# State space rows: token sums, turns, bias, residuals and scaled states rearranged between two expert layers

## What was changed

The waits for the last scatters and the eight loads of expert outputs move from the end of the first expert layer's block into the state space block. The expert outputs of pieces 6 and 7 are added by TensorE (identity products into two banks). The turns are done as 12, 4, 0, 0 instead of 7, 2, 3, 4, the later ones over two banks. The bias of the projection becomes one bf16 product of a matrix of ones with rows that hold the bias split into three bf16 pieces. Kernel matrix 4 is loaded into the room of the first pieces once six pieces are summed. The output has four buffers instead of two. The residual is made by VectorE alone: pieces 0 to 2 ahead of the state transposes, 3 to 7 behind the scaled states; before, GpSimd made pieces 0 to 3. The first quarter of the scaled states is made as two eighths.

```diff
+    def add_outputs(pe, s, out):
+        pe.wait_ge(got[s], 16)
+        for k in range(2):
+            ins = nc.tensor.matmul(out.rearrange("p (j c) -> p j c", j=4), w.ident[:], halves(s)[:, k], start=k == 0, stop=k == 1)
+        ins.then_inc(outputs_summed, 1)
+
-    def combine(dve, s):
+    def combine(dve, s, both=None):
...
-        link(v.tensor_tensor(a0, a0, a1, ALU.add))
-        link(v.tensor_tensor(a0, a0, w.gate[:, 1, s // 2:s // 2 + 1, :].to_broadcast([P, 4, C]), ALU.mult))
+        src = a0
+        if s in SUMMED:
+            dve.wait_ge(outputs_summed, s - SUMMED[0] + 1)
+            src = both.rearrange("p (j c) -> p j c", j=4)
+        else:
+            link(v.tensor_tensor(a0, a0, a1, ALU.add))
+        link(v.tensor_tensor(a0, src, w.gate[:, 1, s // 2:s // 2 + 1, :].to_broadcast([P, 4, C]), ALU.mult))
...
@@ layer_phase, sync
-                for u in range(UN):
-                    sp.wait_ge(w.y_out[layer][u], 16 * len(range(u, NTILE, UN)))
                 if layer == 0:
                     sp.wait_ge(experts.sh_added, NB)
-                    for s in range(2 * NB):
-                        w.first.load(sp, s)
                 else:
+                    for u in range(UN):
+                        sp.wait_ge(w.y_out[layer][u], 16 * len(range(u, NTILE, UN)))
                     combined.sync(sp)
...
@@ s4_core
-        tz = low + [matrix(vflat, (2 + u) * CI * P) for u in range(2)] + low[0:2]
+        tz = low + [matrix(w.room, 0)] + [matrix(vflat, (2 + u) * CI * P) for u in range(2)] + low[0:1]
...
-        EARLY, ON_POOL = 2, 4
+        EARLY = 3
+        PIECES = [(0, GI), (GI, GI)] + [(k * NG // 4, NG // 4) for k in range(1, 4)]
...
-        TURNED = [0, 7, 9, 12, 2 * NI]
+        TURNED = [0, 12, 2 * NI, 2 * NI, 2 * NI]
+        turn_bank = lambda k: bank[:, 4 + (k % 4 if k < NI else k % 2), :]
+        sum_bank = lambda s: bank[:, s, :]
...
@@ sync
+                for u in range(UN):
+                    sp.wait_ge(w.y_out[0][u], 16 * len(range(u, NTILE, UN)))
+                for s in range(2 * NB):
+                    w.first.load(sp, s)
                 for n in range(4):
                     matrix_in(n)
+                sp.wait_ge(x_done, 6)
+                matrix_in(4)
                 sp.wait_ge(s_ps, NI)
-                for n in (4, 5):
+                for n in (5, 6):
                     matrix_in(n)
-                for n in (6, 7):
-                    sp.wait_ge(t_ps, n - 5)
-                    matrix_in(n)
+                sp.wait_ge(t_ps, 1)
+                matrix_in(7)
                 for n in range(NI):
                     sp.wait_ge(y_out, n + 1)
...
-                    sp.dma_start(dst, yl[n % 2]).then_inc(y_st[n % 2], 16)
+                    sp.dma_start(dst, yl[n % 4]).then_inc(y_st[n % 4], 16)
...
@@ vector
+                b_link = Chain(dve, b_step)
+                b_link(v.tensor_copy(piece[0], inb[:]))
+                b_link(v.tensor_tensor(rest[0], inb[:], piece[0], ALU.subtract))
+                b_link(v.tensor_copy(piece[1], rest[0]))
+                v.tensor_tensor(rest[1], rest[0], piece[1], ALU.subtract)
...
+                v.scalar_tensor_tensor(out=inb_rows[:], in0=rest[1], scalar=m.ident[:, 2:3], in1=piece[2], op0=ALU.mult,
+                                       op1=ALU.add).then_inc(inb_set, 1)
...
-                        combine(dve, 2 * b + 2)
+                        combine(dve, 2 * b + 2, sum_bank(6))
                     shifts(b)
                     if b + 1 < NB:
-                        combine(dve, 2 * b + 3)
+                        combine(dve, 2 * b + 3, sum_bank(7))
...
+                for s in range(EARLY):
+                    residual(s)
+                    into_x(s)
                 for n in range(NI):
                     states_out(n)
...
-                PIECE = NG // 4
-                for k in range(4):
-                    gs = slice(k * PIECE, (k + 1) * PIECE)
+                dve.wait_ge(t_ps, 5)
+                for first, PIECE in PIECES:
+                    gs = slice(first, first + PIECE)
...
-                for s in range(ON_POOL, 2 * NB):
+                for s in range(EARLY, 2 * NB):
                     residual(s)
                     ins = into_x(s)
...
@@ gpsimd
-                link = Chain(pool, x_added)
-                pool.wait_ge(modr_set, 1)
-                for s in range(ON_POOL):
...
@@ tensor
-                    nc.tensor.matmul(out.rearrange("p (j c) -> p j c", j=4), m.ident[:],
-                                     inb[:].rearrange("p (o c) -> p o c", o=1).to_broadcast([P, 4, C]), start=True, stop=False, skip_group_check=True)
+                    if s == 0:
+                        pe.wait_ge(inb_set, 1)
+                    nc.tensor.matmul(out.rearrange("p (j c) -> p j c", j=4), w.onesb[:],
+                                     inb_rows[:].rearrange("p (o c) -> p o c", o=1).to_broadcast([P, 4, C]), start=True, stop=False, skip_group_check=True)
...
-                        after(pe, turn_out, k - 3)
+                        after(pe, turn_out, k - 3 if k < NI + 2 else k - 1)
...
-                    pe.wait_ge(hc_done, n // 2 + 1)
+                    pe.wait_ge(hc_done, n + 1 if n < 2 else n // 2 + 2)
...
                 for b in range(NB):
+                    if b == 1:
+                        pe.wait_ge(turn_out, NI)
+                        for s in w.first.summed:
+                            w.first.add_outputs(pe, s, sum_bank(s))
                     transpose(2 * b)
                     transpose(2 * b + 1)
```

More of the change, by code:

```diff
@@ L2313, in powers @@
         sp.dma_start(w.powr4[:, :, gs, :], d.powers[:, :, gs, :]).then_inc(w.p_in, 16)
-    def combine(dve, s):
+    outputs_summed = sem("outputs_summed")
+    SUMMED = (6, 7)
+    halves = lambda s: gat[s].rearrange("p (j k c) -> p k j c", k=2, c=C)
+    def add_outputs(pe, s, out):
[4 more added lines that the diff above has]
+    def combine(dve, s, both=None):
         v = nc.vector
@@ L2330, in first_sum @@
     made.load, made.combine, made.statistics, made.x_done, made.var_done = load, combine, statistics, x_done, var_done
-    made.powers = powers
+    made.powers, made.add_outputs, made.summed = powers, add_outputs, SUMMED
     return made
@@ L2714, in s4_core @@
         hT = [hflat[:, u * ST:(u + 1) * ST] for u in range(2)]
-        yl = [x.rearrange("p (g l) -> p g l", g=GI) for x in (q.rearrange("p k g a b -> p (k g a b)"), y_odd)]
+        late = [flat[:, CI * P + u * ST:CI * P + (u + 1) * ST] for u in range(2)]
+        yl = [x.rearrange("p (g l) -> p g l", g=GI) for x in (q.rearrange("p k g a b -> p (k g a b)"), y_odd, *late)]
+        sflat = s_all[:].rearrange("p t g a b -> p (t g a b)")
+        rest = [sflat[:, u * C:(u + 1) * C] for u in range(2)]
+        piece = [sflat[:, (2 + u) * C:(3 + u) * C].bitcast(BF16)[:, 0:C] for u in range(3)]
+        inb_rows = sb("inb_rows", [P, C], BF16)
         i_step, r_step = sem("i_step"), sem("r_step4")
-        EARLY, ON_POOL = 2, 4
+        EARLY = 3
+        PIECES = [(0, GI), (GI, GI)] + [(k * NG // 4, NG // 4) for k in range(1, 4)]
         pool_normed, last_normed = sem("pool_normed"), sem("last_normed")
-        modr_set, x_added = sem("modr_set"), sem("x_added")
-        TURNED = [0, 7, 9, 12, 2 * NI]
+        modr_set = sem("modr_set")
+        TURNED = [0, 12, 2 * NI, 2 * NI, 2 * NI]
+        turn_bank = lambda k: bank[:, 4 + (k % 4 if k < NI else k % 2), :]
+        sum_bank = lambda s: bank[:, s, :]
         tr_done, hT_done, u_ps, u_out = (sem("str_done"), sem("shT_done"), sem("u_ps"), sem("u_out"))
@@ L2728, in s4_core @@
         t_ps, y_ps, y_out = sem("t_ps"), sem("y_ps"), sem("y_out4")
-        y_st = [sem(f"y_st{u}") for u in range(2)]
+        y_st = [sem(f"y_st{u}") for u in range(4)]
+        b_step, inb_set = sem("b_step"), sem("inb_set")
         with nc.Block(no_gpsimd_drain=True) as block:
@@ L2747, in _ @@
                     dst = bass.AP(d.yt.tensor, n * (CI * TOK), [[P, P], [CG * TOK, GI], [1, P]])
-                    sp.dma_start(dst, yl[n % 2]).then_inc(y_st[n % 2], 16)
-                for u in range(2):
-                    sp.wait_ge(y_st[u], 16 * (NI // 2))
+                    sp.dma_start(dst, yl[n % 4]).then_inc(y_st[n % 4], 16)
+                for u in range(4):
+                    sp.wait_ge(y_st[u], 16 * (NI // 4))
             @block.vector
@@ L2781, in states_out @@
                     v.transpose(dst, src).then_inc(s_out, 1)
+                b_link = Chain(dve, b_step)
[3 more added lines that the diff above has]
+                v.tensor_tensor(rest[1], rest[0], piece[1], ALU.subtract)
+                b_link(v.tensor_scalar(piece[2], piece[1], m.ident[:, 1:2], None, ALU.mult))
+                b_link(v.scalar_tensor_tensor(out=piece[2], in0=piece[0], scalar=m.ident[:, 0:1], in1=piece[2], op0=ALU.mult, op1=ALU.add))
```

(12 more changed lines are left out.)

## The program it belongs to

```python
x = x + gb * _L0_ffn_ref(h, ...)                      # two experts per token and a shared one
h = _layernorm(x, axis=-1) * (1 + ca) + sa            # second block's modulation
x = x + ga * _L1_attn_ref(h, ...)

def _L1_attn_ref(x, in_W, in_b, log_dt, C, log_A_real, A_imag, D_skip, glu_W, glu_b, out_W, out_b):
    x_in = x @ in_W.T + in_b
    u = jnp.swapaxes(x_in, 1, 2)
    ...
    K = jnp.exp(dtA[:, :, None] * jnp.arange(Lseq, dtype=jnp.float32))
    k = 2.0 * jnp.einsum('hn,hnl->hl', Ceff, K).real
    ...                                               # y: causal convolution of u with k, by FFT
    y = y + u * D_skip[:, None]
    y = jax.nn.gelu(y, approximate=False)
    z = jnp.einsum('oh,bhl->bol', glu_W, y) + glu_b[None, :, None]
    a, g = jnp.split(z, 2, axis=1)
    y = jnp.swapaxes(a * jax.nn.sigmoid(g), 1, 2)
    return y @ out_W.T + out_b + x
```

## The kernel as it stood

| what | us |
| --- | --- |
| median of 3 runs (lowest, highest) | 1122.77 (1121.54, 1124.97) |
| the profiled execution's own time | 1125.85 |
| its span in the profile | 1124.4 |
| busy: PE, DVE, ACT, POOL | 952.0, 822.1, 700.1, 471.8 |
| last scatter of the first expert layer issued, at | 764.11 |
| first state product (`states`), at | 811.73 |
| recurrence begins (its memset), at | 818.28 |
| scaling of states begins, at | 831.06 |
| first work of the block behind the stage, at | 858.79 |

### One profiled run, no edit

How to read it: one execution, slowest core, us unless ns; L and a number is a source line. 1 busy time by engine, 2 the same in 40 slices (tenths; PEclk the granted TensorE clock), 3 DMA queues, 4 the chain that set the end, 5 groups by cost and what they waited for, 6 DMA issues and landing times. The chain is left out here.

```text
span 1124.4 us, 26105 instructions
## 1 busy us (share of the span) xinstructions
PE 952.0 (85%) x8765; PEld 614.2 (55%) x8765; DVE 822.1 (73%) x2063; ACT 700.1 (62%) x1459; POOL 471.8 (42%) x539
## 2 busy tenths in 40 slices
PE   4675799999999999998787899994966768999994
PEld 2342333334343333343455687784755557999991
DVE  5888989999999999986676555555696874644444
ACT  3696277778788877776465566673702656666660
POOL 5807222223322111222557745562403176776442
PEclk9886599999999999997888999996978767999996
DMA  7235202111111100001211322547266233332216
GB/s 212 80 111 190 100 30 74 42 40 40 47 50 51 47 31 30 3 9 32 60 61 53 92 80 74 169 124 250 62 160 171 57 104 93 83 105 76 63 56 232
DMA packets 102426, 96.85 MB, mean 86 GB/s; under 512 B 15181, under 2 KB 85672, under 8 KB 102296
## 3 DMA queue, kind: packets, MB, share of 16 engines
q1 hardware_dynamic: 88048, 75.13, 23.1%
q0 software_dynamic: 8640, 17.84, 4.6%
q10 hardware_dynamic: 5608, 2.21, 0.7%
HBM read 60.05 MB, written 34.82 MB: 84 GB/s over the span
## 5 line engine op out<-in xcount | busy, mean ns | idle before, releaser
L598 DVE TENSOR_REDUCE part<-sps 128x2 f32<-128x1024 f32 (+2 forms) x307 | 327.4, 1113 | 25.4 <-PE sps L586 15.8
L1150 ACT ACTIVATE prob<-tpa 128x1024 f32<-128x1024 f32 (+1 forms) x208 | 192.8, 927 | 51.4 <-PE tpa L1096 49.4
L945 POOL TENSOR_SCALAR_AFFINE_SELECT prob<-prob 128x512 f32<-128x512 f32 x128 | 81.2, 647 | 319.3 <-ACT prob L1150 319.3
L2066 POOL DMA_INDIRECT yk<-yo,place x142 | 145.0, 1021 | 106.6 <-ACT yo L2095 86.2
L1116 PE MATMUL ops<-prob,vs 128*32 128x512 f32 (+3 forms) x1536 | 160.9, 507 | 0.3 <-POOL prob L945 0.3
L692 POOL DMA_INDIRECT xg<-pair,slot x128 | 126.0, 984 | 79.8 <-DVE slot L1677 41.7
L1150 ACT ACTIVATE prob<-tpb 128x512 f32<-128x512 f32 (+1 forms) x224 | 126.8, 566 | 40.7 <-PE tpb L1096 40.7
L579 PE MATMUL sps<-pair 48*128 48x512 bf16 (+2 forms) x734 | 132.6, 338 | 10.1 <-DVE part L598 7.8
L2185 PE MATMUL banks<-xT,y 128*128 128x128 f32 x852 | 109.0, 279 | 1.4 <-ACT xT L2075 0.6
L2123 DVE COPY place<-xt 128x1 uint32<-128x1 uint32 x142 | 21.6, 152 | 117.1 <-ACT esg L2089 77.7
L2185 PEld LDWEIGHTS banks<-xT,y 128*128 128x128 f32 x852 | 102.9, 195 | 2.4 <-issue 1.4
(11 more groups left out here) (421 smaller groups left out, 1874.8 us busy)
## 6 DMA issues: line engine op xcount, KB each, us to landing
xt<-xg SPq DMA_DIRECT2D x142, 65.0 KB
qk<-term SPq DMA_DIRECT2D x24, 256.0 KB, 2.6
pair<-qk SPq DMA_DIRECT2D x64, 96.0 KB
arena<-kpad SPq DMA_DIRECT2D x6, 1024.0 KB, 12.4
powers<-powr SPq DMA_DIRECT2D x8, 516.0 KB, 5.7
pair<-powers SPq DMA_DIRECT2D x8, 516.0 KB, 4.6
pair<-qk SPq DMA_DIRECT2D x64, 64.0 KB
pair<-yk SPq DMA_DIRECT2D x8, 512.0 KB, 6.9
```

The lines of the kernel that those rows point to most:

```text
L598: return nc.vector.tensor_reduce(to, src, AX.X, ALU.max, negate=True)
L945: nc.gpsimd.affine_select(out=blk, in_=blk, pattern=[[0, HQ], [1, P]], compare_op=ALU.is_ge, fill=0.0, base=0, channel_multiplier=-1).then ...
L1150: nc.scalar.activation(prob[:, at:at + len(units), 0:n], slot_of(t, m)[:, :, 0:n], ACT.Exp, scale=float(HD) ** -0.5).then_inc(exp_done, 1)
L2066: nc.gpsimd.indirect_dma_start(out=d.yk, out_offset=bass.IndirectOffsetOnAxis(ap=place[:, u:u + 1], axis=0), in_=yo[u][:], in_offset=None) ...
```

## Timing with the edit

Faster: a run takes 0.50% less time than it did.

| | before | after |
| --- | --- | --- |
| time, median, us | 1125.31 (20 runs, 1120.60 to 1131.89) | 1120.44 (20 runs, 1115.49 to 1123.37) |
| span of the profiled execution, us | 1124.4 | 1120.9 |
| stage, last scatter's issue to the next block's first table load, us | 94.74 | 89.75 |

The ratio of after to before is 0.9950, 95% interval 0.9935 to 0.9965: 3.9 to 7.3 us less, 5.6 us in the middle. The forecast was 4.3 us less than the 1122.77 us known then, and its range held the time.

A forecast was written before the change was run, and what follows sets the result against it. The stage was taken as bound in turn by VectorE, the kernel matrices' DMA, and TensorE's state products with VectorE's residuals behind; gains less losses net about 4 us, giving 1118.5 us, range 1112.5 to 1123.5.

The forecast's parts named there:

- The token sums start 1.2 us earlier, since the loads are issued in the new block.: Stage's start: VectorE's sums begin when the first load lands, not when all eight are issued, at 770 instead of 771.22.
- TensorE's sums, in order ahead of the second batch's transposes, and four turns ahead of the second root make the third shift 2.5 us later.: Before the recurrence: 4.1 us of TensorE sums and four moved turns delay ScalarE's roots; third shift 2.5 us later.
- TensorE's sums spare VectorE two adds.: Token sums: TensorE sums two pieces, sparing VectorE two adds of 0.69 us.
- The cheaper bias product spares TensorE most of 1.02 us per piece.: Bias of the projection: the cheaper product saves TensorE most of 1.02 us for each piece.
- The recurrence starts 0.6 us later.: Ahead of the state transposes: three residuals, nine VectorE operations of 0.69 us, start the recurrence about 0.6 us later.
- the hand account: The prediction's reckoning ahead of the recurrence: third shift 2.5 us later, which eats the early start.
- State products start 3 us earlier and end near 850.5; VectorE ends near 855.: Stage's end: three matrices instead of four follow the states, so state products start 3 us earlier; VectorE ended at 857.3 before.
- the last term of its sum: Stage's end: VectorE, with five uncontended residuals, ends near 855 against 857.3.
- Four output buffers remove the last waits.: Output at the stage's end: four buffers remove the last waits; no separate size given.
- The first eighth comes in time for the state products.: Scaled states: their first eighth, about 1.9 us, is ready in time for the earlier state products.
- The stage ends 3 to 4 us earlier.: Whole stage between the two expert layers: ends 3 to 4 us earlier, a little more if the sums find TensorE idle.
- The strongest way to lose it, a further 5 us on the recurrence,: In-order sums and residuals delay the recurrence a further 5 us: not faster, about 1126 us; same 0.30, slower 0.12.

## Afterwards

### Why the prediction was right, and which of its terms were off

**The main cause.** The stage is 5.0 us shorter in the trace, and 3.8 us of that are on VectorE, whose list from the first token sum to the last operation shrank from 86.07 to 82.28 us. The residuals do it: before, GpSimd made four of the eight, two of them beside VectorE, and VectorE's residual operations took 1.17 to 1.22 us each in the mean; alone they take 0.69 us, so eight residuals cost 16.5 us where four had cost 14.3. Three of the eight are made where VectorE used to wait 8.6 us for the states.

The other 1.2 us is the last store of the output, which before ended the stage 1.56 us behind VectorE and now no longer does, with one more kernel matrix loaded early and four buffers for the output. How much of this 1.2 us is due to the change is open: with only the parts ahead of the recurrence changed, and the matrices and buffers of before, the next block also opened 0.33 us behind VectorE. The shorter store path was needed all the same. The last output ended 37.7 us behind the start of the recurrence before, 35.5 us with only the parts ahead of the recurrence changed, and the store behind it took 2.84 us more before; VectorE now ends at 35.6 us. By this estimate, which no run tested, matrices and buffers of before would have held the stage open 2.4 to 4.6 us longer and taken about half of the gain or more. In the changed kernel with only the early matrix loaded late again, the next block opened 2.05 us behind VectorE instead of 0.33.

With only four parts of the change (residuals on VectorE, early matrix, four buffers, eighths) added to the kernel before, the time fell to 0.9942 (0.9921 to 0.9963) of it and the stage to 89.3 us; the whole change gives 0.9950 (0.9935 to 0.9965) and 89.75 us. With four residuals given back to GpSimd in the changed kernel, the recurrence started 1.8 us sooner, but VectorE's work from there on grew by 3.85 us.

In that run VectorE's operation took 0.69 us alone and 1.64 to 1.75 us beside GpSimd, whose own took 1.59 us there and 1.27 us ahead of the recurrence. The rows look like taking turns: a VectorE operation ends 0.55 us behind the end of a GpSimd one (840.11 behind 839.56), the next GpSimd operation 1.12 us behind that (841.23), and so on, 1.67 us for each pair. The Trainium skill, page "SBUF — State Buffer", section "Who interferes with whom", says that an operation of VectorE with two inputs in SBUF contends with an operation of GpSimd that reads SBUF, through a read interface that the two share. The trace agrees: side by side each of the two is slower than alone.

**Point by point.**

- *The token sums start 1.2 us earlier, since the loads are issued in the new block.* Mis-sized. In the profiled execution the first sum comes 7.14 us behind the last scatter against 7.11 us; in the five other kernels with the moved loads 6.26 to 6.77 us. It gives 0 to 0.85 us: the loads wait for the scatters to land all the same (issued 3.24 us behind the last scatter here, 2.44 us before), and the first load lets VectorE start 3.9 us behind its issue, only a little less than the 4.0 us that the issue of all eight took before.
- *TensorE's sums, in order ahead of the second batch's transposes, and four turns ahead of the second root make the third shift 2.5 us later.* Right in kind, over-sized: the third reciprocal came at 797.71 instead of 795.34, 2.4 us later by the clock of the trace, but 0.9 us of that is the later scatter; behind the scatter it is 1.5 us, with root waits of 1.79, 0.94 and 0.93 us. The sums took TensorE 3.8 us, 4.1 forecast.
- *TensorE's sums spare VectorE two adds.* True, and worth nothing: with the adds back on VectorE the recurrence started as soon after the first sum (46.53 against 46.65 us).
- *The cheaper bias product spares TensorE most of 1.02 us per piece.* It takes 0.38 us. What that is worth to the stage no run shows by itself.
- *The recurrence starts 0.6 us later.* Mis-sized, and the 0.53 us later by the clock of the trace is luck: behind the last scatter it started 0.4 us sooner (53.79 against 54.17 us). There the states began 2.45 us sooner (45.17 against 47.62 us), more than the hand account had. The prediction booked the moved turns only as a loss, but before, four of them, 1.91 us in all, stood ahead of the last four projections, and each of these also lost 0.64 us of bias product; no run separates the two. Then VectorE, at its three residuals, read the states late, TensorE stood for 2.2 us, and its second half ran at half clock (below).
- *State products start 3 us earlier and end near 850.5; VectorE ends near 855.* Close by the clock of the trace: 834.10 against 837.15, last product near 850.8, VectorE done at 854.44. Behind the last scatter the products start 4.0 us sooner and VectorE is done 3.8 us sooner, where 2.3 us were forecast. The prediction counted the earlier products among the gains and named residuals free of GpSimd only in the last term of its sum. With matrix 4 loaded late VectorE's part of the stage was the same to 0.1 us, and only 1.7 us were lost, in the store behind it. The products had to be early enough not to hold the end; the time came from VectorE.
- *Four output buffers remove the last waits.* Right: ScalarE waited 2.63, 2.17, 0.24 and 2.66 us for stores before, and not at all after. What the buffers are worth without the early matrix was not run.
- *The first eighth comes in time for the state products.* Right, and without effect: with one whole quarter the state products waited 0.51 us, VectorE's list was 0.45 us shorter, and the next block opened right behind VectorE in both.
- *The stage ends 3 to 4 us earlier.* 4.1 us by the clock of the two traces, 5.0 us behind the last scatter, which itself came 0.9 us later in the second trace. The measured ratio puts the gain of the whole execution at 3.9 to 7.3 us; 4.3 us were forecast. That the total came out near is in part luck: the early start counted at 1.2 us gave nothing in the trace, against that the third shift lost 1 us less than counted and VectorE's list gained more.
- *The strongest way to lose it, a further 5 us on the recurrence,* did not come: the residuals ahead of the states mostly replaced waiting.

**What the prediction did not see.** The halves do not add. The parts ahead of the recurrence alone (moved loads, TensorE's sums, turns, bias) made it start 3.1 us sooner after the first sum and the stage 4.7 us shorter in the trace (0.9983 in the times, 0.9954 to 1.0011, so not settled there); the other parts alone 5.4 us; both together 5.0 us. Of each, 1.2 us is the stretch behind VectorE's end; up to that end the gains are 3.4, 4.2 and 3.8 us. Both live on the same thing, VectorE's wait for the states, 8.6 us before. Earlier states leave 4.6 us of it, and three residuals of 2.06 us no longer fit.

### What to carry to other kernels

Add up one engine's list, work and waits, from the first event of a stage to its last: a change that shortens a wait and a change that fills it with moved work are worth the wait only once. Work handed to GpSimd is not free for VectorE when both take two operands from SBUF; here half of the residuals, made in part beside GpSimd, cost VectorE 14.3 us and all of them without it 16.5 us. When two paths end a stage close behind each other, here VectorE's list and the output's store, shortening one pays only down to the other, so look for both before giving either the credit.

### What the runs showed of the hardware that was not expected

A short stop of TensorE cost more than its length. In the changed kernel TensorE waits 2.2 us in the middle of the states, for VectorE; the busy times and the granted clock of three stretches (us, busy of PE, PEld, DVE, ACT and POOL with their instructions, then PEclk, which is the granted clock as a share of 2.4 GHz, DMA share, GB/s):

```profile
810.20:812.20 2.00, 1.98 (x128) 1.82 (x128) 1.93 (x4) 1.19 (x1) 0.00 (x0) 1.00 0.04 8
812.20:814.40 2.20, 0.00 (x0) 0.00 (x0) 2.13 (x5) 0.00 (x0) 0.00 (x0) 0.99 0.00 0
814.40:818.00 3.60, 3.57 (x136) 3.57 (x140) 3.11 (x6) 0.00 (x0) 0.00 (x0) 0.53 0.02 5
```

The first 128 products take 1.98 us at the full 2.4 GHz; behind the wait the granted clock is 0.53 of that, close to its lower level of 1.2 GHz, and the next 128 take 3.55 us. In the kernel before with only the residuals, the early matrix, the four buffers and the eighths added, TensorE stands for 1.1 us at this place and the clock stays at 1.00:

```profile
817.50:818.60 1.10, 0.05 (x4) 0.05 (x8) 0.45 (x2) 0.00 (x0) 0.00 (x0) 1.00 0.00 0
818.60:821.00 2.40, 2.40 (x126) 2.40 (x128) 1.86 (x4) 0.00 (x0) 0.00 (x0) 1.00 0.11 8
```

So the residuals ahead of the states cost TensorE the stop and 1.6 us of slower products behind it; little of this reached the stage, as VectorE waited only 0.4 us for the states in all. The Trainium skill, page "TensorE: Matmul & The Clock Gate", section "Part 1: The HAM clock gate (the "warmup" mystery)", says that a gate sets TensorE's clock by how busy it has lately been; the granted clock of 1.00, 0.99 and 0.53 in the three stretches of the changed kernel agrees.

The state products meet the lower clock too: before and after, behind waits of 1.4 to 3.6 us for the last kernel matrices, it is 0.50 over their first 4.0 us.
